# Three instead of two experts combined by one-hot products on TensorE

### What does this kernel compute?

```python
def _L0_ffn_ref(x, Wr, br, W_up, b_up, W_down, b_down):
    logits = xf @ Wr + br
    Sm = jax.nn.softmax(logits, axis=-1)
    G_t, idx_t = jax.lax.top_k(Sm.T, k)          # k = 2048 / 8 = 256 tokens for each expert
    G, idx = G_t.T, idx_t.T
    tokens = xf[idx]
    mid = jax.nn.silu(jnp.einsum('keh,ehf->kef', tokens, W_up[group]) + b_up[group])
    out = jnp.einsum('kef,efh->keh', mid, W_down) + b_down
    y = jnp.zeros_like(xf).at[idx].add(G[..., None] * out)
...
x = x + _L0_xattn_ref(_layernorm(x), ctx_1024, ...)
x = x + _L0_ffn_ref(_layernorm(x), ...)
x = x + _L1_xattn_ref(_layernorm(x), ctx_1024, ...)
x = x + _L1_ffn_ref(_layernorm(x), ...)
```

### What was edited?

One more expert goes over to the one-hot products: `SPREAD` is 3, so there are six spread blocks on VectorE and six times four products on TensorE. Five experts are scattered: 3, 4 and 6 are alone in their buffers, 7 is added onto 5. VectorE's adds of the early buffers are reordered: in halves between the spreads, and the third buffer ahead of the PSUM banks.

```diff
-SPREAD = 2
-BUFFER = None, None, 0, 1, 2, 3, 2, 3
-FIRST_USE = 2, 3, 4, 5
+SPREAD = 3
+BUFFER = None, None, None, 0, 1, 3, 2, 3
+FIRST_USE = 3, 4, 5, 6
...
-            sp.wait_ge(added[2], 16 * HALVES * 2)
+            sp.wait_ge(added[2], 16 * HALVES)
...
-            for h in range(HALVES):
-                spread(1, h)
-                half = slice(TILES // 2 * h, TILES // 2 * (h + 1))
-                dve.wait_ge(y_early[0], 16)
-                chain.step(V.tensor_tensor(x_in[:, half, :], x_in[:, half, :], x_mid[:, half, :], ALU.add))
+            front, back = slice(0, TILES // 2), slice(TILES // 2, TILES)
+            spread(1, 0)
+            dve.wait_ge(y_early[0], 16)
+            chain.step(V.tensor_tensor(x_in[:, front, :], x_in[:, front, :], x_mid[:, front, :], ALU.add))
+            spread(1, 1)
+            chain.step(V.tensor_tensor(x_in[:, back, :], x_in[:, back, :], x_mid[:, back, :], ALU.add))
+            spread(2, 0)
             dve.wait_ge(y_early[1], 16)
             chain.settle()
-            chain.step(V.tensor_tensor(x_in[:, :, :], x_in[:, :, :], y_back[1], ALU.add))
+            chain.step(V.tensor_tensor(x_in[:, front, :], x_in[:, front, :], y_back[1][:, front, :], ALU.add))
+            spread(2, 1)
+            chain.step(V.tensor_tensor(x_in[:, back, :], x_in[:, back, :], y_back[1][:, back, :], ALU.add))
+            for i, half in enumerate((front, back)):
+                dve.wait_ge(y_early[2 + i], 16)
+                chain.settle()
+                chain.step(V.tensor_tensor(x_in[:, half, :], x_in[:, half, :], y_back[2][:, half, :], ALU.add))
             chain.settle()
             for b in range(B):
                 x_b = x_in[:, TPB * b:TPB * (b + 1), :].rearrange("p j d -> p (j d)")
                 dve.wait_ge(scattered, HALVES * SPREAD - 1 + b + 1)
                 chain.step(V.tensor_tensor(x_b, scatter_bank[b][:, :], x_b, ALU.add))
-            for i in range(2):
-                span = slice(TILES // 2 * i, TILES // 2 * (i + 1))
-                dve.wait_ge(y_early[2 + i], 16)
-                chain.settle()
-                chain.step(V.tensor_tensor(x_in[:, span, :], x_in[:, span, :], y_back[2][:, span, :], ALU.add))
             chain.settle()
```

### What did one profiled run look like?

How to read it: one execution, slowest core, us unless ns; L and a number is a source line. 1 busy time by engine, 2 the same in 40 slices (tenths; PEclk the granted TensorE clock), 3 DMA queues, 4 the chain that set the end, 5 groups by cost and what they waited for, 6 DMA issues and landing times.

```text
span 223.8 us, 3516 instructions
## 1 busy us (share of the span) xinstructions
PE 177.0 (79%) x1288; PEld 120.7 (54%) x1296; DVE 141.5 (63%) x392; ACT 71.5 (32%) x171; POOL 83.9 (37%) x129
## 2 busy tenths in 40 slices
PE   4789799999998777665870799699907898888990
PEld 4654346664997664532660699654603443645780
DVE  0787887693667777575001561129989867677695
ACT  2314434536146403050220345400001343453340
POOL 3083893605350000007775047485005235051250
PEclk9999999999999999799797589889995999999998
DMA  5999999980002200001121004647600000000013
GB/s 160 401 382 433 405 414 302 286 262 27 26 0 79 34 0 3 0 0 37 50 62 50 3 0 152 250 92 211 187 0 1 0 0 3 0 1 0 3 47 141
DMA packets 19264, 25.21 MB, mean 113 GB/s; under 512 B 3760, under 2 KB 15152, under 8 KB 18608
## 3 DMA queue, kind: packets, MB, share of 16 engines
q1 hardware_dynamic: 17328, 22.29, 28.3%
q0 software_dynamic: 1344, 1.90, 3.9%
q10 hardware_dynamic: 576, 0.81, 1.1%
HBM read 17.85 MB, written 7.14 MB: 112 GB/s over the span
## 4 chain that ended last, share of the span: by engine, by line
PE 48%; DVE 28%; another core or an unknown queue 6%; ACT 6%; issue 4%; DMA 4%; POOL 2%; DVEq 0%; ACTq 0%
PE bank L502 5%; PE bank L1499 4%; PE bank L1509 4%; PE bank L604 4%; DVE m_max L793 3%; PE bank L595 3%; PE bank L559 3%; PE bank L1437 3%; PE bank L542 3%; DMA ctx_rows<-in_ctx 3%; DVE above L1211 3%; PE bank L588 3%; DVE stats L852 2%; PE bank L549 2%
## 5 line engine op out<-in xcount | busy, mean ns | idle before, releaser
L986 POOL DMA_INDIRECT w<-dispatch_rows,slot_token x16 | 15.4, 960 | 38.9 <-DVE slot_token L1267 34.3
L1297 DVE TENSOR_SCALAR xn_t<-bank,w 128x128 f32<-128x128 f32 x16 | 4.9, 346 | 33.4 <-remote 23.9
L999 POOL DMA_INDIRECT y<-xn_t,slot_token x12 | 17.4, 1448 | 15.4 <-DVE xn_t L1297 12.3
L1499 PE MATMUL bank<-rows_t,w_up 128*128 128x256 f32 x48 | 14.7, 452 | 9.4 <-ACT rows_t L1105 9.4
L793 DVE TENSOR_REDUCE m_max<-bank 128x16 f32<-128x512 f32 x24 | 15.4, 685 | 8.4 <-PE bank L516 8.2
L901 POOL TENSOR_SCALAR ln_v<-moments 128x4 f32<-128x4 f32 x11 | 2.1, 194 | 48.0 <-DVE moments L855 47.8
L502 PE MATMUL bank<-xn_t,w_att 128*128 128x512 f32 x32 | 17.8, 673 | 1.8 <-ACT xn_t L707 1.5
L1499 PEld LDWEIGHTS bank<-rows_t,w_up 128*128 128x128 f32 x48 | 10.1, 225 | 11.5 <-ACT rows_t L1105 10.2
L1509 PE MATMUL bank<-w_down,hidden 128*128 128x128 f32 x96 | 14.4, 310 | 2.0 <-ACT hidden L1117 2.0
L707 ACT ACTIVATE xn_t<-bank 128x512 f32<-128x512 f32 x16 | 9.3, 594 | 19.2 <-PE bank L467 11.3
L865 ACT ACTIVATE ln_s<-moments,eps 128x4 f32<-128x4 f32 x16 | 4.8, 297 | 33.1 <-DVE moments L855 32.9
(11 more groups left out here) (167 smaller groups left out, 406.0 us busy)
## 6 DMA issues: line engine op xcount, KB each, us to landing
y<-zero SPq DMA_DIRECT2D x4, 1024.0 KB, 18.1
w2t<-in_w2t SPq DMA_DIRECT2D x1, 2048.0 KB, 13.4
w<-in_w SPq DMA_DIRECT2D x1, 2048.0 KB, 17.9
w_down<-in_w_down SPq DMA_DIRECT2D x1, 1536.0 KB, 24.4
x_in<-in_x SPq DMA_DIRECT2D x4, 256.0 KB, 7.0
dispatch_rows<-xn SPq DMA_DIRECT2D x4, 256.0 KB, 2.5
x_in<-y SPq DMA_DIRECT2D x1, 1024.0 KB
xn<-y SPq DMA_DIRECT2D x1, 1024.0 KB, 5.0
```

The source lines that it names most:

```text
L986: P_.indirect_dma_start(rows[:, c, :], None, dispatch, bass.IndirectOffsetOnAxis(ap=slot_token[:, c:c + 1].bitcast(U32), axis=0)).then_inc ...
L999: P_.indirect_dma_start(y[i], bass.IndirectOffsetOnAxis(ap=slot_token[:, c:c + 1].bitcast(U32), axis=0), expert_out[:, e, h, :], None, com ...
L1499: last = nc.tensor.matmul(pair[f // 2][:, (f % 2) * CAP:(f % 2 + 1) * CAP], w_up[:, e // 2, f, :], rows_t[e % 2][:, :], start=True, stop=True)
```

### How long did it take before?

| | us |
|---|---|
| time, median of 3 runs | 227.62 (222.85 to 229.19) |
| profiled execution, its own time | 225.62 |
| profiled execution, span | 223.8 |
| TensorE busy | 177.0 (79%) |
| VectorE busy | 141.5 (63%) |
| GpSimd busy | 83.9 (37%) |
| ScalarE busy | 71.5 (32%) |

### What happened to the run time?

The edit cost 1.4% of the run time.

The changed kernel takes 228.45 us (median of 10 runs, 225.76 to 231.2), the kernel before 225.9 us (median of 10, 222.85 to 229.91). The ratio is 1.014, 95% interval 1.0075 to 1.0206: slower, by 1.4%, and 2% lies just inside the interval. The ratio is taken from each kernel's fast runs alone, those within 1.5% of its fastest, and so is not the quotient of the two medians. The profiled execution of the changed kernel took 231.3 us, more than its median, and its span of 229.1 us is 5.3 us longer than that of the kernel before. 4.8 us of this stand ahead of the experts' first row transpose (TensorE turns an expert's gathered rows), where the two kernels differ only in the third expert's one-hot tables. So the two traces are compared in stretches that begin at the same event, not by the time since the start of the execution.

What follows compares the result with a forecast made beforehand. The prediction took VectorE and TensorE, handing work to each other in the expert stage's tail, as the bound. It summed 227.6 + 4.8 (two blocks) - 1.3 (clock) = 231.1 and predicted 231.0 us, range 226.5 to 235.0.

Steps and rivals of the forecast that it cites:

- Two more blocks lengthen the spread stage by 4.8 us: Expert stage's tail: two more blocks on TensorE and VectorE move the adds' end from 164.84 to about 169.6 us.
- The two scatters that go are off the path and worth nothing: Expert stage's tail: the next layer's first sum does not wait for GpSimd's scatters, so removing two got no term.
- TensorE's clock gives back about 1.3 us: Behind the first sum: shorter TensorE idle may keep the clock up, saving about 2.5 us at half a chance.
- The way out: First buffer's load about 1 us later: ScalarE's wait goes (2.8 us), plus full 2.5 us of clock; about 227 us.
- The start of the sum: Whole kernel: 227.6 us, the time to which the forecast added 4.8 us and from which it took 1.3 us.

### Why was the prediction right in direction and where its sum failed?

The prediction was 231.0 us (226.5 to 235.0), a loss within 2% as the likeliest case; measured were 228.45 us and a ratio of 1.014. The main cause of the outcome is the work of the third expert's two spread blocks: they stand between the last expert and the next layer's first sum, where TensorE and VectorE take turns. Without those two blocks and with all else of the change (the third expert's share is then missing from the result), the kernel took 0.988 of the time before (221.52 us, interval 0.9816 to 0.9944), where the changed kernel took 1.0117 on the same chip (1.0037 to 1.0197). That the sum came near has luck in it: a gain that it counted did not come, and one that it put at nothing did.

- **Two more blocks lengthen the spread stage by 4.8 us: right in mechanism, somewhat too long.** From the first spread product to the first sum the kernel took 18.61 us before and 22.64 us after, 4.0 us; against the changed kernel without the blocks (18.25 us) it is 4.4 us. The two blocks took TensorE 2 x 3.43 = 6.87 us more; 2.40 us of that came back, since VectorE, with more of its adds done between the blocks, reached the first sum 170.21 - 168.17 = 2.04 us behind TensorE's last product instead of 164.87 - 160.43 = 4.44 us. Of the 0.8 us by which 4.8 us were too long, 0.44 us are a slow first block in the trace that the prediction started from: TensorE's first block took 150.13 - 146.26 = 3.87 us before and 151.00 - 147.57 = 3.43 us after. That TensorE and VectorE come out nearly even at the end was also right: VectorE's adds from PSUM began at 167.70 us, TensorE's last product began at 167.74 us.
- **The two scatters that go are off the path and worth nothing: wrong.** The experts' stage, from the first row transpose to the first spread product, took 40.66 us before and 37.20 us after, and 3.2 us of these 3.46 us stand in the part beside the scatters. That part, from the fifth expert's activation to the first spread product, took 10.82 us in all three traces without the third expert's scatters and 11.95 to 14.04 us in the five with them; with only these scatters and their buffers put back into the changed kernel it was 11.95 us. So 1.1 to 3.2 us came back in a stage that the sum did not look at. The whole stage is no measure of it: two traces of the changed kernel differ in it by 3.57 us (37.20 and 33.63 us), all of it ahead of the fifth expert's activation. The prediction read from the chain of waits that the first sum does not wait for a scatter, and took from it that a scatter costs nothing.
- **TensorE's clock gives back about 1.3 us: wrong.** The clock fell all the same, only less long: 0.72 in the 6 us from 174 us on, against 0.51 in the kernel before, in the 6.2 us from 168.4 us on. And the earlier recovery was worth nothing up to the next layer's first rotary product, since VectorE's own order decides there: it finishes the second batch's normalisation before the first rotary product. That product began 173.69 - 164.87 = 8.82 us behind the first sum before and 179.04 - 170.21 = 8.83 us after, although TensorE's four projections took 3.78 us before and 3.48 us after.
- **The way out, that a later load frees ScalarE from its 3.18 us wait: the effect came, the reason was another.** The wait fell to 1.17 us. But in the kernel before, with the two early loads issued only after the last expert's activations, the wait was still 2.30 us and the time unchanged (1.0022). The wait goes with the third expert's scatters: 2.30 to 3.91 us in five traces with them, 1.17 us in three without.
- **The start of the sum.** 227.6 us was a median of three runs; over ten runs it is 225.9 us. That is 1.7 us of the 2.5 us by which 231.0 was too high.

What stays open: by what the scatters hold up ScalarE and VectorE at the last experts. Where they are late, the profile names no releaser or one that had long ended (in the run with the loads held TensorE had gone on to its next products at 138.89 us, ScalarE began at 140.22 us). Nor is the sum closed to the microsecond. By the times the blocks cost some 5.3 us and the rest of the change gives back 2.7 us; by the traces it is 4.4 us and 1.1 to 3.2 us. In the second trace of the changed kernel 1.3 us more stand behind the first sum (60.21 us), where the low clock lasted longer, but not in the first (58.89 us); the same 60.2 us stand in the kernel before with the new order of adds and the third expert's tables alone, so they are not the blocks'.

One rival for a part of the loss is left. A low clock between 15 and 25 us, with a first row transpose at 108.4 us and later, stood in all five traces of kernels that make the third expert's one-hot tables and in none of the three traces of kernels that do not (105.4 to 106.0 us). If it belongs to the change it is a second cost, of 2.4 to 5.5 us, beside the blocks. The tables are made only from 105.6 us on in these traces, long after the low clock, so no way from the one to the other is seen, and the runs cannot say whether it is chance: the kernel with the new order and the tables alone took 1.0105 (0.9929 to 1.0281) of the time before, and the kernel before, too, spread over 7 us (222.85 to 229.91 us). It does not take the blocks' place: the kernel without them had the late start too (108.39 us), and was faster than the kernel before.

### What carries over to other kernels?

Moving work from an engine with slack to a pair of engines that already take turns cost the full length of the turn here, 6.87 us for two blocks on TensorE, less what the other engine's old work fitted into the gaps (2.40 us). "Nothing waits for it" does not make a transfer free: take it out alone and measure the stage in which it runs, not only the stage in which its result is used, and begin that stage at an event that the transfer can reach, since the work ahead of it varied here by more than the effect. Before counting on a faster clock behind a change, look at which engine's order decides there, and compare traces by stretches between like events when an execution's early part moves by more than the effect.

### What did the runs show of the hardware?

- TensorE's granted clock was 0.50 to 0.52 between 20 and 25 us in five of the eight traced executions and 1.00 in the other three, in a part where all kernels carry out the same work. Where it was low, the first row transpose came at 108.4 to 110.9 us instead of 105.4 to 106.0 us, a difference as large as the change's own effect.
- A 2.4 us run of small keep-warm products after the last spread product did not hold the clock: TensorE then had nothing for 3.25 us, the granted clock was still 1.00 from 170.6 to 174 us, and it was 0.72 in the 6 us from 174 us on, when TensorE worked again.
- One f32 product of 128x128 by 512 columns took 3.43 / 4 = 0.86 us at the granted clock 1.00. The Trainium skill, "FP8 and Floating Point Precision", section "TensorE Precision Notes", counts four passes through the array for true FP32. An estimate from that, at one column in each cycle of the 2.4 GHz level, is 4 x 512 columns in 0.85 us, and the trace agrees.
